# The last two heads' attention output turned from on-chip memory, the other heads' rows loaded during the last head, and the expert weights split in eight parts

### Which function is being tuned?

```python
h = _layernorm(x) * (1 + ca) + sa
x = x + ga * attention(h, w_qkv, b_qkv, w_out, b_out)   # 16 heads of 64, T = 2048
h = _layernorm(x) * (1 + cb) + sb
x = x + gb * ffn(h, Wg, bg, W1, b1, W2, b2)             # 8 experts of 128 x 512 x 128
# ffn: probs = sigmoid(h @ Wg + bg); weights = probs * (probs > 0.5)
#      combined = sum over e of weights[e] * (relu(h @ W1[e] + b1[e]) @ W2[e] + b2[e])
```

### Which lines change?

The output of a head is kept on chip with the two heads of a pair beside each other for each tile, so that the last chunk, heads 14 and 15, can be turned out of it; these two heads are not stored. The 16 tiles of the other 14 heads get a buffer each: 7 are loaded at the beginning of the last head, 7 when its last block is normalised, 2 when the first two blocks are turned. The second expert weights, whose buffer holds the first tiles in the meantime, are loaded behind those. GpSimd splits each expert weight in 4 parts of a high and a low half, the first before and the second after the modulated blocks 0 and 1, and TensorE waits for the part it needs. The spread output bias is added to the input in the last head.

```diff
         vscale = sb("vscale", [P, 4], F32)
-        att = sb("att", [P, 2, NT, DH], F32)
+        att = sb("att", [P, NT, 2, DH], F32)
         eye = sb("eye", [P, P], F32)
...
         w1_f = cs[:].rearrange("p a b -> p (a b)")
         w2_f = stage
 
-        rows = [qk[:, 0:H * DH], qk[:, H * DH:2 * H * DH],
-                *(prob[:, 2 * k:2 * k + 2, :].rearrange("p a b -> p (a b)") for k in range(2)),
-                *(a[:, 4 * k:4 * k + 4, :].rearrange("p a b -> p (a b)").bitcast(F32)
-                  for a in (prob_lo, prob_hi) for k in range(2))]
+
+        prob_flat = prob[:].rearrange("p a b -> p (a b)")
+        values_flat = v16[:, 0, :, :].rearrange("p a b -> p (a b)").bitcast(F32)
+        tile_of = [slice(k * H * DH, (k + 1) * H * DH) for k in range(4)]
+        rows = [*(stage[:, c] for c in tile_of), qk[:, tile_of[0]], qk[:, tile_of[1]], values_flat[:, tile_of[0]],
+                prob_flat[:, tile_of[2]],
+                *(a[:].rearrange("p a b -> p (a b)").bitcast(F32)[:, c] for a in (prob_lo, prob_hi) for c in tile_of[0:2]),
+                prob_flat[:, tile_of[0]], prob_flat[:, tile_of[1]], qk[:, tile_of[0]], qk[:, tile_of[1]]]
+        ROWS_EARLY = 7
+        ROWS_LAST = range(NT - 2, NT)
         spare = v16[:].rearrange("p a b c -> p (a b c)").bitcast(F32)
         xn2 = [spare[:, k * TB:(k + 1) * TB] for k in range(2)]
         h2 = [spare[:, (2 + k) * TB:(3 + k) * TB] for k in range(2)]
...
                     wait(dve, s_att_st[h.par], h.plus(-2).turns(16))
 
                     wait(dve, s_rope, 3 * ROPES)
-                dve.tensor_tensor(att[:, h.par, b * TPB:(b + 1) * TPB, :], vals[:, :, 0:DH],
+                dve.tensor_tensor(att[:, b * TPB:(b + 1) * TPB, h.par, :], vals[:, :, 0:DH],
                                   rden[:].unsqueeze(2).to_broadcast([P, TPB, DH]),
                                   ALU.mult).then_inc(s_att, 1)
 
...
                 else:
                     dve.wait_ge(s_woh, 1)
                     dve.tensor_tensor(wo_lo, wo_f, wo_hi, ALU.subtract).then_inc(s_wo, 1)
+                    dve.wait_ge(s_bias, 1)
+                    dve.tensor_tensor(xt[:], xt[:], ring(1)[:, 0:D].unsqueeze(1).to_broadcast([P, NT, D]),
+                                      ALU.add).then_inc(s_x2, 1)
 
             def slot(h, attend, maximum, placing, projecting):
                 for p in range(NPAIR):
...
                     weights_low(dve, first, j)
             slots(slot)
 
-            dve.wait_ge(s_bias, 1)
-            dve.tensor_tensor(xt[:], xt[:], psJ[:, 1, 0:D].unsqueeze(1).to_broadcast([P, NT, D]),
-                              ALU.add).then_inc(s_x2, 1)
-
             def attention_low(n):
                 dve.wait_ge(s_ah, n + 1)
                 if n >= 4:
...
                 dve.wait_ge(s_x2, done + 1)
                 if b >= 2:
                     dve.wait_ge(s_xT, b - 1)
+                elif b == 0:
+
+                    dve.wait_ge(s_atT, 2 * CH)
                 for t in range(TPB):
                     k = TPB * b + t
                     dve.tensor_scalar(xn2[b % 2][:, t * P:(t + 1) * P], xt[:, k, :], mv[:, k, 0:1],
...
 
 
             pool.wait_ge(s_sc, ALL["sc"])
-            for n, (loaded, full, high, low) in enumerate(((s_ld_w1, w1_f, k1h, k1l), (s_ld_w2, w2_f, k2h, k2l))):
+
+            def split_weights(n):
+                loaded, full, high, low = ((s_ld_w1, w1_f, k1h, k1l), (s_ld_w2, w2_f, k2h, k2l))[n]
                 pool.wait_ge(loaded, 16)
-                pool.tensor_copy(high, full).then_inc(s_fwh, 1)
-                pool.wait_ge(s_fwh, n + 1)
-                pool.tensor_tensor(low, full, high, ALU.subtract).then_inc(s_fw, 1)
-
-            for b in range(NB):
+                for k in range(FW):
+                    c = slice(k * E * HID // FW, (k + 1) * E * HID // FW)
+                    pool.tensor_copy(high[:, c], full[:, c]).then_inc(s_fwh, 1)
+                    pool.wait_ge(s_fwh, FW * n + k + 1)
+                    pool.tensor_tensor(low[:, c], full[:, c], high[:, c], ALU.subtract).then_inc(s_fw, 1)
+
+            def split_block(b):
                 c = slice(b * TB, (b + 1) * TB)
                 pool.wait_ge(s_h2, b + 1)
                 if b == 2:
...
                 pool.tensor_copy(hTh[:, c], h2[b % 2]).then_inc(s_h2h, 1)
                 pool.wait_ge(s_h2h, b + 1)
                 pool.tensor_tensor(hTl[:, c], h2[b % 2], hTh[:, c], ALU.subtract).then_inc(s_h2l, 1)
+
+            split_weights(0)
+            split_block(0)
+            split_block(1)
+            split_weights(1)
+            split_block(2)
+            split_block(3)
 
 
         @block.tensor
...
                             mm = pe.matmul(ring(0)[0:1, 0:D], bvc[:, c:c + 1], wo_f[:, c * D:(c + 1) * D],
                                            start=(c == 0), stop=(c == 7))
                         mm.then_inc(s_bvo, 1)
+                    if not maximum and p == OUTPUT_AT[2]:
+                        pe.wait_ge(s_brow, 2)
+                        pe.matmul(ring(1)[:, 0:D], ones[0:1, :], brow[:, 1, :], start=True, stop=True).then_inc(s_bias, 1)
                     if attend:
                         if p + SCORE_LEAD < NPAIR:
                             score(h, p + SCORE_LEAD)
...
 
             slots(slot)
             pe.wait_ge(s_exp, ALL["exp"])
-            pe.wait_ge(s_att, ALL["att"])
-            pe.wait_ge(s_neg, ALL["neg"])
-
-            pe.wait_ge(s_brow, 2)
-            pe.matmul(psJ[:, 1, 0:D], ones[0:1, :], brow[:, 1, :], start=True, stop=True).then_inc(s_bias, 1)
 
             def turn_unit(n):
                 b, c = n // CH, n % CH
                 if c == 0:
-                    for t in range(TPB):
-                        k = (TPB * b + t) % (2 * TPB)
-                        pe.wait_ge(s_at[k], 16 * (b // 2 + 1))
+                    pe.wait_ge(s_at[b], 16 * TPB)
+                elif c == CH - 1:
+                    pe.wait_ge(s_att, ALL["att"] - NB + b + 1)
                 if n >= 4:
                     pe.wait_ge(s_al, n - 3)
                 for t in range(TPB):
                     mm = pe.transpose(unit_bank(n)[:, t * P:(t + 1) * P],
-                                      rows[(TPB * b + t) % (2 * TPB)][:, c * P:(c + 1) * P], eye[:])
+                                      att[:, TPB * b + t, :, :].rearrange("p a b -> p (a b)") if c == CH - 1
+                                      else rows[TPB * b + t][:, c * P:(c + 1) * P], eye[:])
                 mm.then_inc(s_atT, 1)
 
             def project_unit(n):
                 b, c = n // CH, n % CH
                 w = slice(c * D, (c + 1) * D)
                 pe.wait_ge(s_al, n + 1)
+                if n == 0:
+
+                    pe.wait_ge(s_att, ALL["att"])
                 if c == 0 and b >= 2:
                     pe.wait_ge(s_yc, b - 1)
                 o = psV[:, b % 2, :]
...
                 t = slice(tb * TB, (tb + 1) * TB)
                 w = slice(i * P, (i + 1) * P)
                 o = unit_bank(q)
-                if q == 0:
-                    pe.wait_ge(s_fw, 1)
+                if q < NQ and q % (NQ // FW) == 0:
+                    pe.wait_ge(s_fw, q // (NQ // FW) + 1)
                 if i == 0:
                     pe.wait_ge(s_h2l, tb + 1)
                 if q >= 4:
...
                 g, i, c = q // HC, q % NQ, q % HC
                 w = slice(i * P, (i + 1) * P)
                 o = psV[:, g % 2, :]
-                if q == 0:
-                    pe.wait_ge(s_fw, 2)
+                if q < NQ and q % (NQ // FW) == 0:
+                    pe.wait_ge(s_fw, FW + q // (NQ // FW) + 1)
                 if c == 0:
                     if g >= 2:
                         pe.wait_ge(s_c, multiplied(g - 2))
...
                                                  (Ql, first, hi, ROWS_Q[i], slice(q0, q1)), (Ql, second, lo, ROWS_Q[i], slice(q0, q1))):
                         sp.dma_start(rows[at, k, c].bitcast(F32), src[of, c].bitcast(F32)).then_inc(s_kq[k], 16)
 
+            def load_rows(t):
+                sp.dma_start(rows[t][:, 0:(H - 2) * DH],
+                             att_dram[t * P:(t + 1) * P, 0:(H - 2) * DH]).then_inc(s_at[t // TPB], 16)
+
             def slot(h, attend, maximum, placing, projecting):
                 if attend and maximum and not placing:
 
...
                     sp.wait_ge(s_ke[1], KX * H // 2)
                     sp.wait_ge(s_kx[1], KX * H // 2)
                     sp.wait_ge(s_kq[1], KQ * H // 2)
-                    sp.dma_start(w2_f, w2).then_inc(s_ld_w2, 16)
+
+                    for par in range(2):
+                        sp.wait_ge(s_att_st[par], 16 * (H // 2 - 1))
+                    wait(sp, s_pv, h.count(NS, 0))
+                    for t in range(ROWS_EARLY):
+                        load_rows(t)
                 if projecting:
 
                     load_weights(h.plus(3))
...
                     place_high(h.plus(2), 1)
                     place_low(h.plus(2), 0)
```

(40 more changed lines are left out.)

### What does the profiler show before the change?

How to read it: one execution, slowest core, us unless ns; L and a number is a source line. 1 busy time by engine, 2 the same in 40 slices (tenths; PEclk the granted TensorE clock), 3 DMA queues, 4 the chain that set the end, 5 groups by cost and what they waited for, 6 DMA issues and landing times. The chain is left out here.

```text
span 1102.2 us, 26700 instructions
## 1 busy us (share of the span) xinstructions
PE 1018.2 (92%) x10372; PEld 801.8 (73%) x10372; DVE 908.2 (82%) x1554; ACT 787.5 (71%) x994; POOL 732.9 (66%) x604
## 2 busy tenths in 40 slices
PE   4685999999999999999999999999995988999997
PEld 2463787778777787777877878778874756777775
DVE  7874599999999999999999999997653746878877
ACT  3453677787787877778777787788882666877774
POOL 3355589899899998989989899898899210000000
PEclk9886699999999999999999999999996989999998
DMA  8377224536245463553634536346324470134000
GB/s 221 115 243 184 58 59 102 125 62 135 59 102 122 64 134 72 89 120 67 134 74 88 140 47 134 87 71 154 100 97 173 167 140 1 30 58 81 6 11 10
DMA packets 145200, 108.47 MB, mean 98 GB/s; under 512 B 116489, under 2 KB 121106, under 8 KB 144306
## 3 DMA queue, kind: packets, MB, share of 16 engines
q1 hardware_dynamic: 145074, 106.77, 41.5%
HBM read 37.33 MB, written 18.94 MB: 51 GB/s over the span
## 5 line engine op out<-in xcount | busy, mean ns | idle before, releaser
L449 POOL TENSOR_TENSOR prob_lo<-prob,prob_hi 128x512 f16<-128x512 f32 x480 | 560.3, 1192 | 67.6 <-ACT prob L852 65.4
L851 ACT ACTIVATE prob_hi<-psA 128x1024 f16<-128x1024 f32 (+1 forms) x288 | 281.4, 977 | 159.1 <-PE psA L1141 84.5
L582 DVE TENSOR_REDUCE mxp<-psB 128x1 f32<-128x512 f32 (+3 forms) x640 | 348.3, 601 | 29.4 <-PE psB L1119 16.8
L852 ACT ACTIVATE prob<-psA 128x1024 f32<-128x1024 f32 (+1 forms) x288 | 280.7, 975 | 0.0
L1138 PE MATMUL psA<-Qx,Kx 69*128 69x512 f32 (+3 forms) x640 | 242.0, 382 | 12.1 <-DMA Qx<-negm 9.1
L1168 PE MATMUL psB<-v,prob_hi 128*128 128x65 f16 x2176 | 236.6, 194 | 8.2 <-POOL prob_lo L449 8.1
L1168 PEld LDWEIGHTS psB<-v,prob_hi 128*128 128x128 f16 x2176 | 201.2, 96 | 58.1 <-issue 27.7
L1170 PE MATMUL psB<-v,prob_hi 128*128 128x64 f16 x2176 | 235.5, 196 | 0.0
L1172 PE MATMUL psB<-v,prob_lo 128*128 128x65 f16 x2176 | 233.8, 192 | 0.0
L1141 PE MATMUL psA<-Ql,Kl 128*128 128x512 f32 (+3 forms) x640 | 231.0, 371 | 0.0
L1114 PE MATMUL psB<-Kx,Qx 68*128 68x512 f32 (+3 forms) x640 | 208.1, 415 | 4.8 <-DMA Qx<-qk_parts 2.5
(11 more groups left out here) (176 smaller groups left out, 1454.1 us busy)
## 6 DMA issues: line engine op xcount, KB each, us to landing
Kl<-qk_parts SPq DMA_DIRECT2D x128, 128.0 KB, 3.0
Ql<-qk_parts SPq DMA_DIRECT2D x64, 192.0 KB, 3.3
Kx<-qk_parts SPq DMA_DIRECT2D x64, 128.0 KB
v<-v_scratch SPq DMA_DIRECT2D x32, 256.0 KB, 5.8
att_scratch<-att SPq DMA_DIRECT2D x16, 512.0 KB, 4.2
Qx<-qk_parts SPq DMA_DIRECT2D x32, 192.0 KB
v_scratch<-prob_hi SPq DMA_DIRECT2D x16, 256.0 KB, 2.3
v_scratch<-prob_lo SPq DMA_DIRECT2D x16, 256.0 KB, 2.4
```

What stands on the lines that cost most here:

```text
L449: engine.tensor_tensor(strip(prob_lo, h, j), prob[:, j % (2 * NP), c0:c1], strip(prob_hi, h, j), ALU.subtract).then_inc(s_pl[LOW_BY[j]], 1)
L582: red = dve.tensor_reduce(mxp[:, qt, k0 // TB:k0 // TB + 1], ring(k)[:, col:col + w], AX.X, ALU.max)
L851: act.activation(prob_hi[:, 2 * n:2 * n + 2, :].rearrange("p a b -> p (a b)")[:, c0:c1], scores, ACT.Exp)
L852: act.activation(prob[:, 2 * (p % NP):2 * (p % NP) + 2, :].rearrange("p a b -> p (a b)")[:, c0:c1], scores, ACT.Exp).then_inc(s_exp, 1)
```

### How fast was the old version?

| | us |
|---|---|
| time, median of 3 (range) | 1098.34 (1097.49 to 1099.87) |
| the profiled execution's own time / its span | 1104.03 / 1102.2 |
| TensorE busy, share of the span | 1018.2, 92% |
| VectorE / ScalarE / GpSimd busy | 908.2 / 787.5 / 732.9 |
| TensorE busy in 830 to 840 us (granted clock) | 3.38 of 10 (0.63) |
| TensorE busy in 840 to 850 us | 3.80 of 10 (0.52) |
| TensorE busy in 850 to 860 us | 10.00 of 10 (1.00) |
| VectorE / GpSimd busy in 850 to 860 us | 5.87 / 7.88 of 10 |

### What was expected?

The prediction took the last heads' store, wait and loading back, where nothing computes, to lie wholly on the path. Its sum was 1098.3 - 12.8 + 0.5 = 1086.0 us, range 1083.0 to 1090.0.

### What happened to the run time?

New time over old: 0.9941, so faster.

The changed kernel takes 1090.68 us (median of 14, 1087.95 to 1097.45) against 1098.13 us for the kernel before (median of 14, 1095.90 to 1103.70): a ratio of 0.9941, 95% interval 0.9920 to 0.9962. It is faster by 7.4 us, where 12.3 were forecast.

A forecast was written before the change was run, and what follows sets the result against it.

The forecast's parts named there:

- the hole: Between VectorE's last normalisation (834.71 us) and first projection work (848.00 us): store, wait, loading back; closing it gains 12.8 us.
- The 4 us a tile: Loading the rows back before the projection: about 4 us a tile once issued, about 8 us for the first four together.
- everything behind should move with it: After ScalarE's first copy of the projection: all later work comes earlier by the same 12.8 us.
- the way to a slower kernel: GpSimd's second split at half speed beside VectorE: spread near 914, first combine held 13 us, about 1099 us; slower: 0.02.
- the late spread: Block 0's router weights land at 901 us, about level with VectorE's first combine at 900.7; half a microsecond may be lost.
- Half a microsecond: Allowance of 0.5 us for a loss at the first combine or in the last head.

### Why was the prediction right in part, and where it failed?

**Right: the hole.** The prediction said that the store of the last heads, its wait and the loading back leave a hole of 12.8 us on the path, and that the change closes it. ScalarE's first copy of the projection moved from 847.38 to 834.92 us, 12.46 us earlier, and block 2's reciprocal on VectorE was 12.85 us earlier. Adding the output bias in the last head cost nothing visible: VectorE's last normalisation began 64.54 us behind the loading of the last head's values before, and 64.59 after. (The 4 us a tile that the prediction read for the loading back holds for one buffer; the others took 5.8 to 7.3. Its sum does not use it.)

**Failed: "everything behind should move with it".** The steps behind did not all move, because the change also moved GpSimd's split of the second expert weights, and it now lies on top of VectorE's scaling of block 2 (four operations that normalise the third block of 512 tokens for the second norm). The forecast's sum had no term for that. **This is the main cause of the measured outcome: the round trip's 12.8 us were gained, and 5.8 us of them were lost where the four scalings waited beside the split.** The scalings took 5.38 us instead of 1.12, 4.3 us lost; TensorE waited 5.04 us for the operation behind them and ran its next products at a granted clock of 0.51, its level of 1.2 GHz, where it had 1.00, its level of 2.4 GHz, before; that cost another 1.5 us. With GpSimd's new order put alone into the kernel before, the time rose from 1097.73 to 1104.45 us and the scalings took 5.39 us. With two of the split's four parts held back until block 2 was scaled, the scalings took 1.78 us and the changed kernel 1084.21 us. With the scalings made by ScalarE beside an unchanged split it took 1084.47 us; about 1 us of that gain is that VectorE was spared the scalings altogether. With the scalings' collision mostly or wholly taken away, then, the time lay in the forecast range of 1083 to 1090 us.

**The right pair, the wrong victim.** The prediction did name busy VectorE beside GpSimd's split as the way to a slower kernel, but it let GpSimd pay: the split at half its speed, a spread of the router weights near 914 us and a time of 1099 us. The split was hardly slower, 14.1 us in eight pieces against 12.7 in two, and against 13.8 for the first weights in the same eight pieces with no scaling beside them; VectorE paid. The trace before gave no price for a scaling beside the split, since there the split ended 8 us ahead of the first scaling (857.88 and 865.85 us). What could be read from it was the order: in its new place, from 871.5 to 884.5 us, the split would lie over the scaling of block 2, 890.54 us less 12.8, at 877.7. It also held a hint that VectorE's work can stretch while GpSimd works. VectorE's low halves of the scores, made while GpSimd makes others, took 1.48 us at one place and 0.69 at another (no run tested why):

```profile
824.07 1.48 DVE L449 TENSOR_TENSOR prob_lo<-prob,prob_hi 128x512 f16<-128x512 f32 x1 [4.56 <-ACT prob L852]
828.70 0.69 DVE L449 TENSOR_TENSOR prob_lo<-prob,prob_hi 128x512 f16<-128x512 f32 x1 [3.15 <-ACT prob L852]
```

**Mis-sized: the late spread.** Half a microsecond was set aside for the router weights, spread late, or for the last head. In the changed kernel the router weights landed near 902 us and the first combine, VectorE's first product with them, itself late, came at 906.49 us. With two parts of the split held back the combine did wait for them, 2.43 us. The kernel still took 1084.21 us, and from ScalarE's first hidden activation of the experts to the end 207.3 us against 207.8 without that wait: the wait was not on the path.

Why VectorE waits is not settled by these runs down to the wire, but they agree with one page of the Trainium skill. The Trainium skill, "SBUF — State Buffer", section "Who interferes with whom", says that VectorE and GpSimd share a pair of ports to SBUF, the on-chip memory that holds the tiles, that an operation such as `tensor_scalar` can take both pairs and then needs the shared one, and that whoever comes first keeps it for the whole instruction. The traces agree: from SBUF to SBUF one scaling took up to 2.50 us beside the split against 0.34 otherwise, while the low halves of the projection, which read one operand from PSUM, the memory that TensorE writes, kept their 0.69 us beside the same split. The page adds that an operation with two inputs in SBUF meets GpSimd's reads too. The traces agree: with parts held back, such a subtraction of the experts took up to 2.61 us instead of 0.69.

### What carries over to other kernels?

When a wait is taken off the path, list what each other engine does in the time that moves, and lay the new order over the old trace at its new times: an operation of GpSimd that was harmless beside one of VectorE's stages can hold up the next. In these runs VectorE's work from SBUF to SBUF was what to keep away from long GpSimd instructions: scalings of 0.34 us took up to 2.50 beside them. VectorE's subtractions with one operand in PSUM kept their 0.69 us, and the same scalings on ScalarE took 0.48 us each. Two halves of a change are worth timing apart: here one half gains about 13 us, and the other, alone, costs 6.7.

### What was not expected of the hardware?

One wait of VectorE cost more than its length. After 5.04 us without work TensorE's products of 512 columns took 0.63 us instead of 0.39, so 4.3 us of waiting became 5.8 us. With parts of the split held back the wait at this place was 1.44 us, and the products behind it took 0.40.

The same work reaches the end of the heads at different times: 834.3 us in the profile of the kernel before and 827.75 us with only the split's order changed, which acts later. TensorE's granted clock early on differs with it, 0.71 from 100 to 150 us in the one and 0.82 in the other; what sets it is not shown. Single executions are therefore compared better from the heads' end than by their whole time.
